# Expert rows gathered through an inverse table, and the mixture's first front laid into the memory attention

### Which function is being tuned?

```
# layer 0, experts (E = 8, H = 896)
scores = xf @ gate_w.T                       # xf = layernorm(x), 2048 x 256
weights, idx = top_k(scores, 2); weights = softmax(weights)
mid = silu(xf @ W1[e].T) * (xf @ W3[e].T)
y = sum over the 2 chosen experts of weights * (mid @ W2[e].T)
x = x + y
# layer 1, memory attention
h = layernorm(x); qp = h @ Wq.T
mem = kv[argmax(qp @ kv.T)]                  # one row of the memory for each token
mk, mv = split(mem @ Wkv.T)
x = x + (softmax(qh @ mk.T * scale) @ mv) @ Wc.T      # 16 heads of 16
# layer 1, mixture (N_r = 16, N_s = 2)
u = layernorm(x)
g = top 2 of softmax(u @ centroids.T + biases), the others 0
x = x + u + sum_e g_e * (u @ Wr[e].T + br[e]) + (u @ (Ws[0]+Ws[1]).T + bs[0]+bs[1]) / 2
```

### What does the change do?

Two independent things.

**1. Rows of the experts.** The zero fill of `xs`, `xs` itself, the load of the rows in `route` and the 32 scatters with their wait are gone. `feed_forward` keeps the normalized rows in one SBUF tile (`normed_rows`) and stores them token by token in the DRAM array `normed`; the end of its block no longer waits for that store (`rows_stored` is waited for by the first gather). `route` keeps the slots as floats too (`slot_f`). At the head of `experts` the table is inverted: VectorE makes the slot's block of 128 and row in it (4 small operations, 32 elements), then for each of the two choices two operations of 736 elements and one of 2048 elements, all for a one-hot matrix; TensorE sums 32 matmuls (128x128 by 128x46) in `ps_i`; VectorE copies the result to integers, `token_of`, the token of every slot (0 for an empty one). GpSimd then issues 2 indirect DMAs (128 rows each) a tile, from `normed` to `x_in`: tiles 0 and 1 at the head, tile t+2 after the middle of tile t. SP's load of `x_in` is gone.

**2. Mixture.** `mixture` no longer is a block; it returns for each engine a function `first` and a function `rest`. `first(p)`, the front of sequence 0, is called at the end of slot p of the memory attention's step 7 (`LAST`), `rest` after its last step. `att` is one SBUF tile for all 8 sequences, read in place, as are the sums; the stores and loads of `att` and `xb` are gone. The mixture's PSUM banks are those of the memory attention, released by `max_done`, `near_emptied`, `far_emptied` and `exps_done`.

```diff
@@ feed_forward, SP
                     if t.within():
-                        sp.dma_start(xs_share[t.n], c.zeros[0:xs_share.shape[1], :].unsqueeze(1).to_broadcast(
-                            xs_share.shape[1:])).then_inc(zeroed, 16)
...
-                        sp.dma_start(out_normed[older.n], res_n[older.slot][:, :, :]).then_inc(res_n_stored[older.slot], 16)
+                        sp.dma_start(normed_out[older.n], normed_rows[:, older.n * TT:(older.n + 1) * TT, :]).then_inc(rows_stored, 16)
@@ route
-                for b in range(BATCHES):
-                    sp.dma_start(rows[:, b * TT:(b + 1) * TT, :], normed[b]).then_inc(rows_loaded, 16)
...
-                pool.wait_ge(rows_loaded, 16 * BATCHES)
-                pool.wait_ge(zeroed, 16 * BATCHES)
-                for k in range(2):
-                    pool.wait_ge(slots_done, k + 1)
-                    for t in range(NT):
-                        nc.gpsimd.indirect_dma_start(xs[:, :], bass.IndirectOffsetOnAxis(ap=slots[:, k, t:t + 1], axis=0),
-                                                     rows[:, t, :], None).then_inc(scattered, 16)
-                pool.wait_ge(scattered, 16 * 2 * NT)
@@ experts, SP
-                            sp.wait_ge(turned, ahead.n - 1)
-                        sp.dma_start(x_in[ahead.slot][:, :, :], xs_t[ahead.n]).then_inc(x_loaded[ahead.slot], 16)
@@ experts, TensorE (called before the pipeline)
+                def invert():
+                    for k in range(2):
+                        pe.wait_ge(blocks_done, 2 * (k + 1))
+                        pe.wait_ge(rows_done, k + 1)
+                        for n in range(NT):
+                            mm = nc.tensor.matmul(ps_i[:, 0:QS], its_row[:, k, n, :], its_block[:, k, n, :],
+                                                  start=(k == 0 and n == 0), stop=(k == 1 and n == NT - 1))
+                    mm.then_inc(inverted, 1)
@@ experts, VectorE (called before the pipeline)
+                    for k in range(2):
+                        nc.vector.tensor_tensor(in_block[:, k, :, :], block_numbers[:, :].unsqueeze(1).to_broadcast([P, NT, QS]),
+                                                block_of[:, k, :].unsqueeze(2).to_broadcast([P, NT, QS]), ALU.is_equal).then_inc(blocks_done, 1)
...
+                        nc.vector.tensor_tensor(its_row[:, k, :, :], row_numbers[:, :].unsqueeze(1).to_broadcast([P, NT, P]),
+                                                row_of[:, k, :].unsqueeze(2).to_broadcast([P, NT, P]), ALU.is_equal).then_inc(rows_done, 1)
+                    dve.wait_ge(inverted, 1)
+                    nc.vector.tensor_copy(token_of[:, :], ps_i[:, 0:QS]).then_inc(inverse_done, 1)
@@ experts, GpSimd
+                def gather(t):
+                    if t.n == 0:
+                        pool.wait_ge(rows_stored, 16 * BATCHES)
+                        pool.wait_ge(inverse_done, 1)
+                    if t.before(2):
+                        pool.wait_ge(turned, t.n - 1)
+                    for k in range(TT):
+                        at = t.n * TT + k
+                        nc.gpsimd.indirect_dma_start(x_in[t.slot][:, k, :], None, rows[:, :], bass.IndirectOffsetOnAxis(
+                            ap=token_of[:, at:at + 1], axis=0)).then_inc(x_loaded[t.slot], 16)
...
+                    if t.plus(2).within():
+                        gather(t.plus(2))
@@ memory_attention, every engine
-                    sp.dma_start(out_sums[b], sums[:, b, :, :]).then_inc(sums_stored, 16)
...
-                    sp.dma_start(out[n], att[n % 2][:, :, :, :].rearrange("p t h e -> p t (h e)")).then_inc(att_stored[n % 2], 16)
...
+                first, rest = mix_tensor(pe)
                 for t in STEPS:
...
                         if p == 6 and within(made):
                             score_rows(made)
+                        if t == LAST:
+                            first(p)
+                rest()
@@ mixture, TensorE
-                        pe.wait_ge(att_loaded[t.slot], 16 * (t.turn + 1))
+                pe.wait_ge(*att_done(t.n))
...
+                    pe.wait_ge(*released["maxima"])
```

753 lines of the change are left out of this document (402 added, 351 removed).

### What does the profiler show before the change?

One profiled execution on the slowest core, in us unless ns is written; L12 is line 12 of the kernel. 1 busy time (PEld: TensorE's weight loads), 2 busy tenths in 40 slices (PEclk: granted clock), 3 DMA queues, 4 the chain that ended last, 5 costly groups with the idle time before them and its releaser, 6 DMA issues. The chain is left out here.

```text
span 1318.4 us, 26395 instructions
## 1 busy us (share of the span) xinstructions
PE 1055.0 (80%) x9362; PEld 736.7 (56%) x9362; DVE 881.7 (67%) x2437; ACT 613.2 (47%) x1228; POOL 549.0 (42%) x766
## 2 busy tenths in 40 slices
PE   3988887987399830499999999972688857999998
PEld 2755554553288720388888888861355423545553
DVE  5577787886256640377787788832799724777776
ACT  2276666777255300366676676632377640000000
POOL 4257763345246637246555655647552000100010
PEclk8599999999699955699999999995699986999999
DMA  7444334331223232667777767515433120001000
GB/s 204 124 115 114 103 100 138 97 98 49 67 70 123 99 116 103 251 237 252 261 246 244 267 242 238 197 49 172 124 107 89 57 73 25 25 31 34 17 9 16
DMA packets 127398, 164.27 MB, mean 125 GB/s; under 512 B 13075, under 2 KB 106022, under 8 KB 124326
## 3 DMA queue, kind: packets, MB, share of 16 engines
q1 hardware_dynamic: 123686, 153.41, 36.1%
q0 software_dynamic: 3584, 9.18, 2.1%
HBM read 117.01 MB, written 45.35 MB: 123 GB/s over the span
## 5 line engine op out<-in xcount | busy, mean ns | idle before, releaser
L1911 PE MATMUL moe_ps_u<-moe_x_hl,moe_up_hl 128*128 128x256 f16 x1932 | 219.9, 276 | 12.8 <-DVE moe_x_hl L2001 12.4
L1911 PEld LDWEIGHTS moe_ps_u<-moe_x_hl,moe_up_hl 128*128 128x128 f16 x1932 | 189.5, 99 | 39.9 <-DVE moe_x_hl L2001 13.0
L2166 PE MATMUL mix_ps_e<-wr_hl,mix_u_hl 128*128 128x512 f16 x768 | 173.6, 382 | 0.0
L1994 DVE SCALAR_TENSOR_TENSOR moe_up_hl<-moe_up_in,moe_up_hl 128x512 f16<-128x512 f32 x161 | 104.9, 718 | 53.3 <-ACT moe_up_hl L1945 53.3
L547 ACT ACTIVATE dec_probs<-dec_ps_t 128x768 f32<-128x768 f32 (+1 forms) x128 | 117.2, 916 | 50.2 <-PE dec_ps_t L446 48.8
L2040 POOL CAST moe_mid_hl<-moe_mid 128x256 f16<-128x256 f32 x161 | 75.9, 471 | 148.8 <-DVE moe_mid L2011 139.7
L2278 DVE SCALAR_TENSOR_TENSOR mix_acc<-mix_ps_e,mix_shares,mix_acc 128x256 f32<-128x256 f32 x256 | 110.4, 477 | 40.2 <-PE mix_ps_e L2166 39.8
L2166 PEld LDWEIGHTS mix_ps_e<-wr_hl,mix_u_hl 128*128 128x128 f16 x768 | 75.2, 99 | 84.2 <-issue 2.5
L2011 DVE SCALAR_TENSOR_TENSOR moe_mid<-moe_ps_u,moe_mid 128x256 f32<-128x256 f32 x161 | 68.4, 425 | 71.2 <-ACT moe_mid L1962 70.9
L1945 ACT ACTIVATE moe_up_hl<-moe_up_in 128x512 f16<-128x512 f32 x161 | 86.3, 626 | 62.2 <-DMA moe_up_in<-in_moe_w 62.2
L2042 POOL TENSOR_TENSOR moe_mid_hl<-moe_mid,moe_mid_hl 128x256 f16<-128x256 f32 x161 | 108.3, 672 | 12.9
(11 more groups left out here) (276 smaller groups left out, 1968.8 us busy)
## 6 DMA issues: line engine op xcount, KB each, us to landing
moe_up_in<-in_moe_w SPq DMA_DIRECT2D x23, 1792.0 KB, 7.8
moe_down_in<-in_moe_w SPq DMA_DIRECT2D x23, 896.0 KB, 4.6
dec_q_dram<-dec_q_hl SPq DMA_DIRECT2D x48, 128.0 KB, 2.2
dec_k_dram<-dec_k_hl SPq DMA_DIRECT2D x48, 128.0 KB, 2.0
dec_q_st<-dec_q_dram SPq DMA_DIRECT2D x64, 96.0 KB, 2.6
dec_k_st<-dec_k_dram SPq DMA_DIRECT2D x64, 96.0 KB, 2.6
xs<-zeros SPq DMA_DIRECT2D x8, 736.0 KB
moe_x_in<-xs SPq DMA_DIRECT2D x23, 256.0 KB, 4.3
```

Source lines behind the costliest of these rows:

```text
L1911: mm = nc.tensor.matmul(bank[:, m, :], up_hl[t.slot][:, w, m, dc, f * P:(f + 1) * P], x_hl[t.slot][:, x, dc, :], start=(dc == 0 and w == x ...
L1994: nc.vector.scalar_tensor_tensor(up_hl[t.slot][:, LO, :, :, at].rearrange("p m c h -> p (m c) h"), up_in[t.slot][:, :, :, at].rearrange("p ...
L2166: mm = nc.tensor.matmul(ps_e[fill % RING][:, :, :], u_hl[t.slot][:, r, dc, k * P:(k + 1) * P], wr_hl[:, m, dc, 2 * q:2 * q + 2, :], start= ...
```

### How fast was the old version?

| | |
|---|---|
| median of 3 runs | 1321.3 us (1317.92 to 1322.89) |
| the profiled execution, its own time | 1320.19 us |
| its span, first to last instruction | 1318.4 us |
| granted TensorE clock, mean | 0.893 |
| TensorE busy | 1055.0 us (80%) |
| VectorE busy | 881.7 us (67%) |
| ScalarE busy | 613.2 us (47%) |
| GpSimd busy | 549.0 us (42%) |
| DMA | 164.27 MB |

### What did the forecast say?

The prediction saw the time to be had where TensorE stands still: GpSimd's scatters and the memory attention's end. Head 36.1, seam 18.0 and first pass 4.2 give 58.3 us off 1320.19: 1262 predicted, range 1250 to 1275.

### What happened to the run time?

Change in run time: -4.4%.

The change takes **1260.7 us** (median of 4 runs, 1259.99 to 1265.33), the kernel before beside it 1319.6: a ratio of 0.956, 95% interval 0.953 to 0.960. Forecast were 1262 and a range of 1250 to 1275. The profiled execution took 1259.99 us with a span of 1258.2, so it is 60.2 us shorter than the one that the prediction was made against (1320.19).

A forecast was written before the change was run, and what follows sets the result against it.

The forecast's parts named there:

- Head: From the routing's end to the experts' first product: scatters replaced by table and gathers, gain 36.1 us.
- Table: Head of the experts: VectorE's inversion 8.5 us with waits, last 16 matmuls 1.0, copy 0.3; table there at 499.8 us.
- step from table to second issue: Head of the experts: GpSimd issues two gathers 1.27 us apart, the second at 501.1 us.
- Landing: Head of the experts: rows land 6.9 us after the second gather's issue, the loaded value; lower bound 2.8 us.
- transposes, copy and split: Head of the experts: from landed rows to the first product 2.5 us.
- Loop: Experts' loop: two gathers a tile hide behind 10.2 us of cover from issue to need; cost 0.
- Rival (c): Experts' loop: gathers wait for VectorE's seven splits by the port rule, 0.8 us late a tile, 18 us, 1280; chance 0.08.
- Rival (d): Experts' loop: gathers' packets take turns with the up load's, TensorE waits, 1335 at 3.5 us a tile; chance 0.02.
- Seam: Memory attention's steps 7 and 8 with the mixture's front laid in: 4.7 us late at the end, gain 18.0 us.
- First pass: Mixture's first pass: runs at full clock, a further 4.2 us gained, between 0 and 4.2.
- rival (b): Seam: clock stays or falls to half (4.2 us) and front's waits reach 10 us (5.3 more), 1271; chance 0.17.
- Feed-forward and stores: Feed-forward and memory attention: dropping zeros, row loads and `att`/`xb` transfers gains 0, at best 2 us.

The follow-up runs named there:

- e5: The change with VectorE's seven up splits of tile 0 held until tile 0's rows have landed; 1261.7 us (1 run).
- e4: The change with tile 1's up load and all loads behind it issued only when tile 0's rows have landed; 1257.9 us.
- e9: The change with the table's two columns for tile 0 made before the other 44; 1257.2 us.
- e10: The change with tile 0's table first, tile 1's loads behind tile 0's rows, and the first shared product inside step 8; 1251.8 us.
- e6: The change with two more gathers of the same rows into spare buffers ahead of each tile's two; 1285.8 us.
- e2: The kernel before with the fused mixture alone, zero fill, scatters and loads of rows kept; 1303.8 us.
- e11: e2 with 34 matmuls whose results nobody reads, put where TensorE waits in steps 7 and 8; 1298.9 us.

### Why was the prediction right?

**Head (36.1 forecast, 38.0 measured).** Table at 11.4 us after the routing's end, measured 10.8: the sizes from the earlier trace rows, 0.92 and 2.29, held to the hundredth, and the last 16 matmuls took 0.77, not 1.0. The step from table to second issue was mis-sized: 1.3 us taken, 2.6 measured, 0.9 of it a start that GpSimd needs in any case (e5), the rest longer gathers. Landing was mis-sized the other way: 6.9 taken (its row gives 7.0), 4.4 measured. The reason given for a value above 2.8, loads beside it, is right (e4, e9, e10); only, the gather was issued when most of the weights had gone, so it stood behind less of them. The transposes, copy and split took 2.5 us, as forecast. The errors of 0.6, 1.3 and 2.5, of which the second went the other way, leave 1.9 us: the sum of the head is closer than its terms.

**Loop (0 forecast, 0.7 gained).** 333.8 against 334.4 us. No tile waits for its rows. Rival (c) has its mechanism, at a harmless size: the two gathers of a tile take 1.25 and 1.46 us beside the splits, where e6's real ones, issued behind the splits, take 0.95. A gather is not held until the seven splits are over. The Trainium skill, SBUF — State Buffer, section on who interferes with whom, has whoever comes first keep the shared port pair for one whole instruction; the extra 0.3 to 0.5 us, less than a split of 0.61 (4.29 / 7), agrees with that and not with a lock for all seven. The prediction made the rule stricter than the section does, which also infers that `tensor_tensor` with both inputs in SBUF leaves free the side of the pair that writing descriptors needs. Rival (d), given 0.02, named a real danger: e6 shows rows up to 9.1 us behind their issue once the up load is ahead of them. That their packets take turns, as (d) has it, is not shown; what decides is which was issued first. The change is spared because its gathers are issued 1.4 to 2.6 us before that load, an order that the prediction had in its rows (562.3 and 565.32) and did not use.

**Seam (18.0 forecast, 18.1 measured).** From step 7's start to the first pass 20.9 us, and 21.0 forecast. Slot by slot: scores of slot 2 at 5.1 us (forecast 5.3), values of slot 3 at 7.8 (8.0), last divide 4.5 us late (4.7). The walk through the queues of three engines, with each operation's time from the trace, gave every place within 0.3 us. The waits were where it put them: 0.77 for the low part of `att`, 0.41 for that of `u`, and 1.42 twice, for a divide behind residual sum and statistics and for one behind the choice of experts.

**First pass (4.2 forecast, 2.6 measured).** Here the step failed: "in the change TensorE has no long rest before it, and I take the full clock". There is no long rest, but TensorE is busy 3.8 of 7 us, and the clock fell all the same. e2 and e9 show that more of rival (b) was possible (in e2 2.6 us up to the first pass and 1.9 in it, beyond the change's); e11, with the holes filled, gets the 4.2 in full. The forecast of 1262 owes part of its closeness to luck: 1.9 us too little gain in the head against 1.6 too much in the pass.

**Feed-forward and stores (0 forecast).** From the first operation of the feed-forward's VectorE (x's low part) to the routing's end 138.8 us against 138.1. Over all traces it is 138.1 to 139.1 with the zero fill (before, e2, e11) and 136.1 to 138.8 without: within that spread no gain from 5.9 MB less can be told, and nothing is lost.

### What carries over to other kernels?

A stretch in which one engine issues transfers while all others stand is worth its length less the chain that takes its place (here 58.3 us became 20.2). That chain was forecast within 2 us by walking it link by link, with single links off by up to 2.5. The link that needs care is the small transfer that lands beside large ones: what is issued ahead of it decides, not its own size. Before an issue is moved earlier, move the loads that it would queue behind.

Where a half-idle tail runs into a full pass, count TensorE's busy share and not only its longest rest: the clock of the pass behind is part of the tail's price, and it can be had by moving real work in (4.4 us here, 1.5 of them from the clock), or with fillers.
